# Attention scores of two stages in two 64-row halves, K on half as wide a diagonal, another order of the interleaved threads

### Which function is being tuned?

```
t = t + L2_attn(ln(t))   # 16 heads of 32, logits * 32**-0.5, strictly upper mask, softmax
t = t + L2_ffn(ln(t))    # ternary weights, rows quantised to 127 steps
t = t + L3_attn(ln(t))   # 32 query heads of 16 in 8 groups, 8 key/value heads, biases, softmax
t = t + L3_ffn(ln(t))    # 512 -> 2048 -> 512, gelu of h rounded to steps of 0.1

L2: logits = einsum('bhqd,bhkd->bhqk', q, k) * scale ; softmax ; einsum('bhqk,bhkd->bhqd', attn, v)
L3: attn_score = einsum('bghnd,bgsd->bghns', q, k) * scale ; softmax ; einsum('bghns,bgsd->bghnd', attn_prob, v)
```

### What does the change do?

Each score matmul becomes two, of 64 rows each (`e` = 0, 1): the head mask is 2 heads wide (stage A) or 4 (stage B) instead of 4 and 8, with both halves of the 128 partitions on the same columns of K, and the two row halves write to two PSUM banks. Columns per matmul halve, from 144 to 72 and from 288 to 144, and the number of matmuls doubles. GpSimd's spread of K writes half as many elements. Stage A's scores take two neighbouring banks per sample (stage B's did already). The factor 32**-0.5 moves from the masking instruction of VectorE, which becomes a plain addition over two banks, to the factor with which Q leaves PSUM. The order of heads within the probabilities changes, and the readers follow it. The strings that order the threads are new, and in the loop they are no longer the same on all engines.

```diff
-        sa.bk = work_a[:, 0:2 * KC * W2_].rearrange("p (b n) -> p b n", b=2)
+        sa.bk = work_a[:, 0:2 * KC * PAIR].rearrange("p (b n) -> p b n", b=2)
...
-        sb_.bk = work_b[:, 0:2 * W3_].rearrange("p (b n) -> p b n", b=2)
+        sb_.bk = work_b[:, 0:2 * HALF3].rearrange("p (b n) -> p b n", b=2)
...
         LOOP = {
             'pe': (
-                'BBBABBBABBAABABABBABABABABABABBABBABABBABABABABABABABABABABB'
-                'BBACABCACBCACBCAAACCCCBCCACBABCCBCBCBBABCCCCBCCCABCCCCBACCCA'
-                'CBACBBCBACCBCCBCBCABCAB'),
+                'BBBBABBBABABABABABABABABABABABBABBABABBAABABABABABABBABBACAB'
+                'BBBACABACBACBCACAACCCCBCACCABBCCBBCBCBABCCCCBCACCBCCCCABCCCA'
+                'ACBCBBCBACCBCCBCBCBACBA'),
...
                             if n == 2:
-                                b = take(i, ("s", n, s), lg_ok, s + 1)
+                                b = take(i, ("s", n, s), lg_ok, s + 1, 2)
                                 for c in range(KC):
-                                    r = mm(banks[(c % 2) * QW:(c % 2 + 1) * QW, b, (c // 2) * W2_:(c // 2 + 1) * W2_],
-                                           st.qt[:, c, s * S:s * S + QW], st.bk[:, s % 2, c * W2_:(c + 1) * W2_],
-                                           start=True, stop=True)
+                                    for e in range(2):
+                                        rows, cols = slice(e * QW, (e + 1) * QW), slice((c % 2) * QW, (c % 2 + 1) * QW)
+                                        r = mm(banks[cols, b + e, (c // 2) * PAIR:(c // 2 + 1) * PAIR],
+                                               st.qt[rows, c, s * S:s * S + QW],
+                                               st.bk[rows, s % 2, c * PAIR:(c + 1) * PAIR], start=True, stop=True)
                             else:
                                 b = take(i, ("s", n, s), cen_ok[3], s + 1, 2)
                                 for j in range(2):
-                                    r = mm(banks[0:PAIR, b + j, 0:W3_],
-                                           q3s[:, s, 2 * j:2 * j + 2, :].rearrange("p j q -> p (j q)"),
-                                           st.bk[:, s % 2, :], start=True, stop=True)
+                                    for e in range(2):
+                                        rows = slice(e * QW, (e + 1) * QW)
+                                        r = mm(banks[0:PAIR, b + e, j * HALF3:(j + 1) * HALF3],
+                                               q3s[rows, s, 2 * j:2 * j + 2, :].rearrange("p j q -> p (j q)"),
+                                               st.bk[rows, s % 2, :], start=True, stop=True)
...
-                                        k = (c // 2) * 2 + e
+                                        k = e * 2 + c // 2
...
-                                        o = j * W3_ + k * PAIR
+                                        o = (k // 2) * W3_ + j * HALF3 + (k % 2) * PAIR
...
-                masks = {2: (block2, pair2, HB2, KC), 3: (block3, pair3, G3, 1)}
+                masks = {2: (half2, pair2, HB2 // 2, KC), 3: (half3, pair3, G3 // 2, 1)}
...
-                                y = bank("s", n, s)[:, 0:w].rearrange("p (h k) -> p h k", k=S)
-                                v.scalar_tensor_tensor(x, y, SC2, rep(causal[:, :], 1, [P, nb, S]), ALU.mult,
-                                                       ALU.add).then_inc(lg_ok.sem, 1)
+                                b = bank_of[(lead[0], "s", n, s)]
+                                y = banks[:, b:b + 2, 0:W2_].rearrange("p e (h k) -> p e h k", k=S)
+                                m3 = rep(rep(causal[:, :], 1, [P, nb // 2, S]), 1, [P, 2, nb // 2, S])
+                                v.tensor_tensor(st.pr[0:rows, h, 0:w].rearrange("p (e h k) -> p e h k", e=2, k=S), y,
+                                                m3, ALU.add).then_inc(lg_ok.sem, 1)
...
+                    v.tensor_tensor(half2[:, :], block2[:, 0:HB2 // 2], block2[:, HB2 // 2:], ALU.add)
+                    v.tensor_tensor(half3[:, :], block3[:, 0:G3 // 2], block3[:, G3 // 2:], ALU.add)
...
-                    plain = {"q2": (DQ2, 2.0 ** -23), "k2": (DK2, 2.0 ** -23), "q3": (DQ3, 2.0 ** -23),
+                    plain = {"q2": (DQ2, SC2 * 2.0 ** -23), "k2": (DK2, 2.0 ** -23), "q3": (DQ3, 2.0 ** -23),
```

More of the change, by code:

```diff
@@ L132, in build @@
         block3 = sb("block3", [P, G3])
+        half2 = sb("half2", [P, HB2 // 2])
+        half3 = sb("half3", [P, G3 // 2])
         pair2 = sb("pair2", [P, 2])
@@ L164, in build @@
         W3_ = G3 * S
+        HALF3 = W3_ // 2
         NP3 = G3 // 2
@@ L174, in build @@
         sa.yt = sa.vt
-        work_a = sb("work_a", [P, 2 * KC * W2_ + 2 * KC * PAIR])
+        work_a = sb("work_a", [P, NT * C])
         sa.xn = work_a[0:TT, 0:NT * C].rearrange("p (t c) -> p t c", t=NT)
         rows_xn = kv_a[0:TT, 2 * KC * T - NT * C:].rearrange("p (t c) -> p t c", t=NT)
-        sa.bk = work_a[:, 0:2 * KC * W2_].rearrange("p (b n) -> p b n", b=2)
-        sa.bvt = work_a[:, 2 * KC * W2_:].rearrange("p (b n) -> p b n", b=2)
+        sa.bk = work_a[:, 0:2 * KC * PAIR].rearrange("p (b n) -> p b n", b=2)
+        sa.bvt = work_a[:, 2 * KC * PAIR:].rearrange("p (b n) -> p b n", b=2)
         after_a = sb("after_attention_a", [P, 2 * KC * P + 2 * 4 * P + 3 * 2 * W2_])
@@ L196, in part @@
             return region[:, at[0] - n:at[0]]
-        work_b = part(2 * W3_ + 2 * PAIR + 6 * W3_)
+        work_b = part(2 * HALF3 + 2 * PAIR + 6 * W3_)
         sb_.xn = work_b[0:TT, 0:NT * C].rearrange("p (t c) -> p t c", t=NT)
-        sb_.bk = work_b[:, 0:2 * W3_].rearrange("p (b n) -> p b n", b=2)
-        sb_.bvt = work_b[:, 2 * W3_:2 * W3_ + 2 * PAIR].rearrange("p (b n) -> p b n", b=2)
-        sb_.pr = work_b[:, 2 * W3_ + 2 * PAIR:].rearrange("p (b n) -> p b n", b=3)
+        sb_.bk = work_b[:, 0:2 * HALF3].rearrange("p (b n) -> p b n", b=2)
+        sb_.bvt = work_b[:, 2 * HALF3:2 * HALF3 + 2 * PAIR].rearrange("p (b n) -> p b n", b=2)
+        sb_.pr = work_b[:, 2 * HALF3 + 2 * PAIR:].rearrange("p (b n) -> p b n", b=3)
         sb_.prt = part(4 * W3_)[0:PAIR, :].rearrange("p (b n) -> p b n", b=2)
@@ L374, in build @@
             'pe': (
-                'ACAWWCCAWWCCAWCACCCWCAWCCCAWCCAACWCACCWCCCACACWAWCAWWAWCCCWC'
-                'CAWCACWACCACACCACCACDADCDDADDDDDDADDADDADDDDDDADDADDDDDDADAD'
-                'AAAADDADDADDADDDDADAAA'),
+                'WWACAWCCAWCCAWCACCCWCAWCCCAWCCAAWCCACCWCCCACACWAWCAWWACWCCCW'
+                'CACWACAWCACACCACDCADCDDCACADDDDDDADDADDADDDDDDADDADDDDDDADAD'
+                'AAAADDADDDDADDADDADAAA'),
             'act': (
-                'ACAWWCCAWWCCAWCACCCWCAWCCCAWCCAACWCACCWCCCACACWAWCAWWAWCCCWC'
-                'CAWCACWACCACACCACCACDADCDDADDDDDDADDADDADDDDDDADDADDDDDDADAD'
-                'AAAADDADDADDADDDDADAAA'),
+                'WACAWWCCAWCCAWCACCCWCAWCCCAWCCAAWCCACCWCCCACACWAWCAWWACWCCCW'
+                'CACWACAWCACACCACDCADCDDCACADDDDDDADDADDADDDDDDADDADDDDDDADAD'
+                'AAAADDADDDDADDADDADAAA'),
             'dve': (
-                'ACAWWCCAWWCCAWCACCCWCAWCCCAWCCAACWCACCWCCCACACWAWCAWWAWCCCWC'
-                'CAWCACWACCACACCACCACDADCDDADDDDDDADDADDADDDDDDADDADDDDDDADAD'
-                'AAAADDADDADDADDDDADAAA'),
+                'WACAWWCCAWCCAWCACCCWCAWCCCAWCCAAWCCACCWCCCACACWAWCAWWACWCCCW'
+                'CACWACAWCACACCACDCADCDDCACADDDDDDADDADDADDDDDDADDADDDDDDADAD'
+                'AAAADDADDDDADDADDADAAA'),
             'pool': (
-                'ACAWWCCAWWCCAWCACCCWCAWCCCAWCCAACWCACCWCCCACACWAWCAWWAWCCCWC'
-                'CAWCACWACCACACCACCACDADCDDADDDDDDADDADDADDDDDDADDADDDDDDADAD'
-                'AAAADDADDADDADDDDADAAA'),
+                'WACAWWCCAWCCAWCACCCWCAWCCCAWCCAAWCCACCWCCCACACWAWCAWWACWCCCW'
+                'CACWACAWCACACCACDCADCDDCACADDDDDDADDADDADDDDDDADDADDDDDDADAD'
+                'AAAADDADDDDADDADDADAAA'),
             'sp': (
-                'ACAWWCCAWWCCAWCACCCWCAWCCCAWCCAACWCACCWCCCACACWAWCAWWAWCCCWC'
-                'CAWCACWACCACACCACCACDADCDDADDDDDDADDADDADDDDDDADDADDDDDDADAD'
-                'AAAADDADDADDADDDDADAAA'),
+                'WACAWWCCAWCCAWCACCCWCAWCCCAWCCAAWCCACCWCCCACACWAWCAWWACWCCCW'
+                'CACWACAWCACACCACDCADCDDCACADDDDDDADDADDADDDDDDADDADDDDDDADAD'
+                'AAAADDADDDDADDADDADAAA'),
         }
@@ L396, in build @@
             'pe': (
-                'BBBABBBABBAABABABBABABABABABABBABBABABBABABABABABABABABABABB'
-                'BBACABCACBCACBCAAACCCCBCCACBABCCBCBCBBABCCCCBCCCABCCCCBACCCA'
-                'CBACBBCBACCBCCBCBCABCAB'),
+                'BBBBABBBABABABABABABABABABABABBABBABABBAABABABABABABBABBACAB'
+                'BBBACABACBACBCACAACCCCBCACCABBCCBBCBCBABCCCCBCACCBCCCCABCCCA'
+                'ACBCBBCBACCBCCBCBCBACBA'),
             'act': (
-                'BBBABBBABBAABABABBABABABABABABBABBABABBABABABABABABABABABABB'
-                'BBACABCACBCACBCAAACCCCBCCACBABCCBCBCBBABCCCCBCCCABCCCCBACCCA'
```

(16 more changed lines are left out.)

### What does the profiler show before the change?

One profiled execution on the slowest core, in us unless ns is written; L12 is line 12 of the kernel. 1 busy time (PEld: TensorE's weight loads), 2 busy tenths in 40 slices (PEclk: granted clock), 3 DMA queues, 4 the chain that ended last, 5 costly groups with the idle time before them and its releaser, 6 DMA issues.

```text
span 2638.6 us, 50844 instructions
## 1 busy us (share of the span) xinstructions
PE 2288.9 (87%) x20004; PEld 1757.3 (67%) x20004; DVE 1829.9 (69%) x4599; ACT 1439.6 (55%) x3347; POOL 683.2 (26%) x931
## 2 busy tenths in 40 slices
PE   1556989898998989899898989989898998999988
PEld 1335776776777677677767767776776777676756
DVE  4765677768666776866677686668768666766654
ACT  3644655556465555645555565655556555554634
POOL 0111323223232322313232232323223222323212
PEclk9777999998999999899999989999998999999989
DMA  4310000000000000000000000000000000000000
GB/s 156 120 35 10 19 19 10 11 19 19 19 19 19 10 10 19 19 19 19 19 10 10 19 19 19 19 19 10 10 19 19 19 19 19 10 1 10 1 10 10
DMA packets 83102, 57.27 MB, mean 22 GB/s; under 512 B 67888, under 2 KB 67888, under 8 KB 80944
## 3 DMA queue, kind: packets, MB, share of 16 engines
q1 hardware_dynamic: 82864, 54.02, 7.3%
HBM read 35.14 MB, written 18.87 MB: 20 GB/s over the span
## 4 chain that ended last, share of the span: by engine, by line
PE 58%; DVE 23%; ACT 6%; issue 3%; POOL 2%; DVEq 0%; ACTq 0%; POOLq 0%
PE banks L497 37%; PE banks L546 4%; DVE ln_stats_a L1187 3%; PE banks L592 3%; PE banks L577 2%; PE banks L588 2%; PE banks L540 2%; PE banks L561 2%; DVE after_attention_a L1269 2%; PE banks L567 2%; PE banks L508 2%; ACT after_attention_a L1143 1%; ACT work_a L967 1%; DVE after_attention_a L1468 1%; PE banks L645 1%
## 5 line engine op out<-in xcount | busy, mean ns | idle before, releaser
L497 PE MATMUL banks<-region_b,hi_w 128*128 128x288 f16 x2048 | 381.5, 287 | 0.0
L893 POOL TENSOR_TENSOR region_b<-qT_b,region_b 128x288 f16<-128x288 f32 x256 | 224.8, 882 | 527.5 <-ACT region_b L1110 527.4
L497 PE MATMUL banks<-xT_hi_b,hi_w 128*128 128x288 f16 x1024 | 310.5, 303 | 1.0 <-DVE xT_lo_b L1216 1.0
L497 PE MATMUL banks<-xT_lo_b,hi_w 128*128 128x288 f16 x1024 | 310.4, 303 | 0.0
L497 PE MATMUL banks<-xT_hi_b,lo_w 128*128 128x288 f16 x1024 | 309.5, 302 | 0.0
L497 PE MATMUL banks<-region_b,lo_w 128*128 128x288 f16 x1024 | 293.6, 287 | 0.0
L497 PEld LDWEIGHTS banks<-region_b,hi_w 128*128 128x128 f16 x2048 | 201.3, 98 | 50.4
L1260 DVE TENSOR_REDUCE row_max_b<-banks 72x16 f32<-72x576 f32 x128 | 95.7, 747 | 163.1 <-PE banks L546 162.9
L1091 ACT ACTIVATE h_steps<-banks,descale 128x288 int16<-128x288 f32 x256 | 127.4, 498 | 147.7 <-PE banks L497 147.3
L831 POOL TENSOR_TENSOR work_a<-kvT_a,block 128x576 f32<-128x576 f32 x128 | 154.3, 1211 | 72.8 <-ACT kvT_a L1042 44.9
L588 PE MATMUL banks<-ident,after_attention_a 128*72 128x128 f32 x512 | 94.9, 317 | 88.0 <-DVE after_attention_a L1277 87.5
(11 more groups left out here) (294 smaller groups left out, 6590.3 us busy)
## 6 DMA issues: line engine op xcount, KB each, us to landing
kvT_a<-conv_out SPq DMA_DIRECT2D x64, 144.0 KB, 3.4
out_tokens<-region_b SPq DMA_DIRECT2D x16, 576.0 KB, 3.7
after_attention_a<-in_x SPq DMA_DIRECT2D x13, 576.0 KB, 3.8
conv_out<-after_attention_a SPq DMA_DIRECT2D x13, 576.0 KB, 2.9
region_b<-in_w SPq DMA_DIRECT2D x6, 1024.0 KB, 4.6
region_b<-in_q SPq DMA_DIRECT2D x2, 1024.0 KB, 5.4
lo_w<-in_o SPq DMA_DIRECT2D x2, 1024.0 KB, 9.5
lo_w<-in_w SPq DMA_DIRECT2D x2, 1024.0 KB, 4.5
```

Of the source, the lines that this page charges most:

```text
L497: r = mm(dst, wp[:, c, cols], xp[:, c, :], start=(c == 0 and k == 0), stop=(c == chunks - 1 and k == 2))
L893: pool.tensor_tensor(al[:, g, :], hs[:, g % FB, :], ah[:, g, :], ALU.subtract).then_inc(al_ok.sem, 1)
```

### How long did it take before?

| | before |
|---|---|
| median of 3 runs | 2640.29 us |
| profiled execution, its own time | 2640.34 us |
| its span | 2638.6 us |
| mean granted TensorE clock | 0.935 |
| TensorE matmul busy | 2288.9 us (87%) |
| VectorE busy | 1829.9 us (69%) |
| ScalarE busy | 1439.6 us (55%) |
| GpSimd busy | 683.2 us (26%) |
| chain that ended last | PE 58%, DVE 23%, ACT 6%, issue 3%, POOL 2% |

### What was predicted before the run?

The prediction took TensorE to bound the loop. Score savings of 38 + 26 = 64 us over 128 samples, three quarters of them (about 48 us) reaching the end, gave 2592 us, range 2555 to 2630.

### Did it help?

Run time went down by 2.2%.

The changed kernel takes 2583.9 us (median of 4 runs, 2579.12 to 2584.76) against 2639.59 us before: a ratio of 0.9784, 95% interval 0.9772 to 0.9796, so 55.7 us or 2.2% faster. The profiled execution took 2584.76 us, its span is 2583.0 us, and its mean granted TensorE clock is 0.907 (before: 0.935).

A forecast was written before the change was run, and what follows sets the result against it.

The forecast's parts named there:

- a stage B sample save 0.3 us of TensorE time: Stage B's scores: four side-by-side pairs of 144 columns at 0.65 us replace 1.06 us, less some 0.1 us for entering tiled mode.
- a stage A sample 0.2 us: Stage A's scores: four sets of four matmuls with half the columns take an estimated 0.45 us instead of 0.65 us.
- the overlap of row halves from that of column strips: Score matmuls: those in different column strips run side by side, and the row halves, going to different banks, should too.
- The cost of the mode change: Stage B's scores: entering the tiled mode was expected to cost some 0.1 us a sample.
- three quarters of that time reach the end: Whole kernel: of 64 us of TensorE time saved over 128 samples, about 48 us should shorten the run.
- the 48 us forecast: Whole kernel: the gain counted on, three quarters of 64 us of TensorE time.
- GpSimd's halved spreads: GpSimd's spread of K: off the path, busy 82.4 us in 300 us of the loop, so worth almost nothing.
- two banks per sample make TensorE wait sooner: Stage A's scores: two banks per sample make `take` wait sooner, one reason not all savings reach the end; no separate size.
- the forecast's sum: Scores of both stages over 128 samples: 38 + 26 = 64 us of TensorE time.
- The forecast's way to slower: Score matmuls: row halves do not overlap, stage B pays about 0.1 us more a sample, waits grow; about 2665 us, slower 0.08.

### Why the forecast of 2592 us was right, and which of its steps missed

**The main cause: two half-height matmuls run at the same time, in stage B.** With the scores of stage B split into row halves and nothing else but the new order of threads, the kernel took 2589.1 us; with both halves fed from the same 64 rows (which leaves out the upper half's scores) it took 2639.9 us, while the number of instructions, their sizes, the banks, GpSimd's shorter spread and the order stayed. Those 50.8 us are the overlap. In the trace the eight instructions hold TensorE 0.65 us when the halves lie on different rows, starting in pairs, and 1.12 us when they lie on the same ones. The Trainium skill states this under "TensorE: Matmul & The Clock Gate", section "Part 3: Packing small matmuls — row/col tiling": small-K matmuls on distinct row groups run concurrently. The trace agrees, with the 0.65 us against 1.12 us.

**The forecast had a stage B sample save 0.3 us of TensorE time and a stage A sample 0.2 us: right.** It took the overlap of row halves from that of column strips, which the trace before showed, as eight column-tiled instructions took only 0.39 us. Measured: 1.06 to 0.65 us with 0.09 us more for entering the tiled form, so 0.32 us in stage B; 0.65 to 0.41 us, so 0.24 us in stage A. The cost of the mode change was part of the sum. The Trainium skill, "TensorEngine Tiling (Array Packing)", section "Key Properties", says that a change of tiling mode drains TensorE. The trace agrees, with the 0.09 us between full-height and half-height matmuls.

**The forecast let three quarters of that time reach the end, one share for both stages: this step missed, and its misses cancelled.** By that share stage B was to bring 29 us and stage A 20 us, and the new order nothing. Measured in the new order, stage B's halves took off 45.3 us (2634.4 to 2589.1 us), more than the 41 us that they save TensorE (128 samples of 0.32 us). Stage A's halves save TensorE 31 us (128 of 0.24 us) and took off 5.2 us (2589.1 to 2583.9 us). The new order by itself took off 6.6 us. That the sum came out near the 48 us forecast is in part luck. The forecast had named the reason on stage A's side, as TensorE waits there for VectorE's softmax, but spread one factor over both stages. Stage A's halves without stage B's were not run.

**The group time did not follow TensorE's work in small steps, and why is open.** A group of 8 samples in the loop took 153.6 us before, with the new order alone, and with both halves on the same rows; it took 150.2 us with stage B's halves alone and with the whole change (150.18 and 150.16 us). Yet the run on the same rows has 1.2 us a group more TensorE work than the new order alone, and the whole change has 1.9 us less (8 samples of 0.24 us) than stage B's halves alone. Stage B's halves save 2.6 us a group (8 of 0.32 us) and moved the group by 3.4 us. Of the 5.2 us that stage A's halves bring, 4.2 us show in the trace between the first and the last of a run of 132 float16 matmuls that comes once a group, nearly all of them behind the last full group of the loop.

**Where stage A's 31 us went: not settled.** Two things are in the traces. The first is VectorE: in one group of the changed kernel the chain of waits runs for 10 us (1027.2 to 1037.5 us) over its softmax of stage A and, between its steps, stage B's residual and layer norm, and the score matmuls are not on it there. The second is the clock: from 1037.5 us on the chain runs over TensorE, most of it at 1.2 GHz until 1050 us. Behind two waits of TensorE of some 2 us each its granted clock is at 1.2 GHz for 13.6 us in most groups of the changed kernel; with the new order it was mostly 10.2 us without stage A's halves (with stage B's or without), and 6.8 us in the kernel before. Another 6.8 us at 1.2 GHz stand elsewhere in the group, in most groups of all of them. As an estimate from these rows, 3.4 us more at half the clock cost up to 1.7 us of the 1.9 us that stage A's halves save a group. With matmuls of no use put into the two waits, the clock in the 40 us of this stretch rose from 0.83 to 0.91, and TensorE reached the next dense product 2 us sooner; but it then waited for ScalarE, ran 6.8 us at 1.2 GHz from there on, and the kernel took 2585.7 us, no less. The 2525 to 2560 us that I had put on this run fell, but the run does not rule the clock out: the stretch at 1.2 GHz was halved and moved, not removed.

**The forecast held GpSimd's halved spreads to be worth almost nothing: right as far as it was tried.** Stage B's are still there in the run with both halves on the same rows, and that run is as slow as the kernel before (1.0004, 0.9995 to 1.0014). Stage A's, the larger part (GpSimd is busy 683.2 us before, 670.1 us with stage B's halves alone, 604.7 us after), were not tried apart, but all of stage A's part brings only 5.2 us.

**The forecast said that two banks per sample make TensorE wait sooner: a real wait, of no visible price.** TensorE waits 23.5 us in the loop for the mask addition to free banks, which it did not before. But its waits on VectorE at the two places of stage A's attention sum to 47.0 us in the same stretch, against 45.0 us with stage B's halves alone, where there is one such place. That speaks for VectorE's time being waited for once, at one place or at two; one bank per sample with stage A's halves was not run.

**What was left out of the forecast's sum: the order.** The new strings alone bring 6.6 us (0.9976, 0.9966 to 0.9985). The halves in the old order bring 31.5 us; both together bring 56. So some 18 us belong to the pair: with the halves a group of the loop takes 151.6 us in the old order and 150.2 us in the new one, where without them it takes 153.6 us in either. Stage B's 45.3 us are therefore what its halves bring in the new order; in the old one the halves of both stages together bring less. Which wait the new order takes out was not tried.

**The forecast's way to slower, no overlap and about 2665 us: not the case.** The halves overlap. The run in which stage B's could not was at 2639.9 us; one in which stage A's could not either was not made.

### What carries over to other kernels?

A float32 product over a block diagonal wastes its rows. Half as wide a diagonal, with the two row halves as separate matmuls into two banks, did stage B's scores in 0.65 us instead of 1.06 us, because the halves run side by side. Price each place by itself: here the halves among other TensorE work took off 45 us where 41 us of TensorE time were saved, and those in the attention where TensorE waits for VectorE took off 5 us of 31. One factor for both hides that. Ask also which order of the threads the figure holds for: in the old order both places together gave 31.5 us. Filling a wait with matmuls of no use tests whether a low clock costs time, but read the trace behind it as well as the total: here the clock rose, the next product came 2 us sooner, and another stretch at 1.2 GHz behind another wait took that back.

### What did the runs show of the hardware that was not expected?

- With all matmuls of the lower half ahead of those of the upper half in the program, the kernel took the same 2584.9 us, and two matmuls ran at once from the first 0.04 us on. So the order in the program did not keep the halves apart; what brings them together was not tried.
- A matmul over 64 rows takes as long as one over 128: eight float32 instructions of 144 columns, all on the same 64 rows, took 1.12 us, four of 288 columns on 128 rows 1.06 us. In this case the gain of fewer rows is the overlap alone.
- The granted clock fell with a kernel that got faster: 0.935 before, 0.907 after. With the two levels, 2.4 and 1.2 GHz, at 1 and 0.5, an estimate is (1 - 0.935) x 2 x 2638.6 = 343 us at 1.2 GHz before and (1 - 0.907) x 2 x 2583.0 = 480 us after, and in the loop the longer stretches follow waits of TensorE in stage A's attention.
- The time of a group took steps: 153.6 us in three kernels and 150.2 us in four others, with 1.2 and 1.9 us of TensorE work a group between kernels of the same time. Where TensorE's work grew or shrank, its time at 1.2 GHz did the opposite: 13.6 us in a usual group with both halves on the same rows, 17.0 us with the new order alone and with stage B's halves alone, 20.4 us with stage A's halves too. Whether the clock is what holds the group's time was not tried.
